# A graph network on one core: the order of work inside a step of the attention layers

### What does this kernel compute?

```python
def gat_layer(x, W, al, ar, b, src, dst):          # x: 6250 x 256, 4 heads of 64
    z = (x @ W).reshape(n, HEADS, ODIM)
    el = sum(z * al, axis=-1); er = sum(z * ar, axis=-1)
    e = leaky_relu(el[src] + er[dst], 0.2)
    e_max = segment_max(e, dst)
    ex = exp(e - e_max[dst])
    denom = segment_sum(ex, dst)
    out = segment_sum(z[src] * (ex / denom[dst])[:, :, None], dst)
    return elu(out + x + b)
```

### What does the change do?

Only the order inside a step changes. On VectorE the rest of the maximum of group `v + 1` and its differences come right after the window's sums; node work, picks and the scores of `v + 2` come last. On TensorE the transpose of the maximum goes ahead of the second half of the row sums, and `block_er` behind them. On ScalarE the exponentials of `v + 1` are taken in the middle of step `v`, after the scaling of `v`, and the copy of the next indices goes behind that scaling.

```diff
--- before.py
+++ after.py
@@ -1604,16 +1604,12 @@
             for v in range(2):
                 copy_hotT(v)
 
-            def step(quad, r, ahead):
-                v = quad * 4 + r
-                u = r % 2
+            def exponentials(v, r, u):
                 act.wait_ge(diff_ready, v + 1)
                 nc.scalar.activation(numerators(r), lanes(diff[u]), ACT.Exp).then_inc(ex_ready, 1)
                 nc.scalar.activation(fac[u][:, :], fd[u][:, :], ACT.Exp).then_inc(ex_ready, 1)
-                if ahead >= 2:
-                    copy_hotT(v + 2)
-                if ahead >= 4:
-                    group = stage_sources(nc, act, m, v + 4, idx[r], idx_ready)
+
+            def scale_odd_rows(v, r):
                 act.wait_ge(ex_ready, v * 2 + 2)
                 for k in range(3, G, 2):
                     for h in range(HEADS):
@@ -1621,6 +1617,19 @@
                         ins = nc.scalar.activation(head_rows(r, k, h), head_rows(r, k, h), ACT.Copy,
                                                    scale=zg[r][:, at:at + 1])
                 ins.then_inc(rows_act_ready, 1)
+
+            exponentials(0, 0, 0)
+
+            def step(quad, r, ahead):
+                v = quad * 4 + r
+                u = r % 2
+                if ahead >= 2:
+                    copy_hotT(v + 2)
+                scale_odd_rows(v, r)
+                if ahead >= 4:
+                    group = stage_sources(nc, act, m, v + 4, idx[r], idx_ready)
+                if ahead >= 1:
+                    exponentials(v + 1, (r + 1) % 4, 1 - u)
                 act.wait_ge(part_summed, v + 5)
                 act.wait_ge(summed, v + 1)
                 nc.scalar.copy(sums, ps_part[:, 0:D + HEADS]).then_inc(sums_ready, 1)
@@ -1806,11 +1815,11 @@
                     hand_back(v + 1)
                 if ahead >= 2:
                     spread_er(v + 2)
+                if ahead >= 1:
+                    transpose_max(v + 1)
+                tile_sums(v, r, 1).then_inc(part_summed, 1)
                 if ahead >= 3:
                     block_er(v + 3, (r + 3) % 4, quad * 16 + (16 if r == 0 else 32))
-                tile_sums(v, r, 1).then_inc(part_summed, 1)
-                if ahead >= 1:
-                    transpose_max(v + 1)
                 if r == 0:
                     spread(quad)
                 if r >= 2 and layer == 0:
@@ -2018,28 +2027,26 @@
                 scale_first(v - 1, 1 - u, base)
                 scale_rows(r, 1, 2).then_inc(rows_scaled, 1)
                 add_window(v - 1, 1 - u, base)
+                if r < 3:
+                    slot.base = load_base(dve, m, v)
+                if ahead >= 1:
+                    into_tiles(v + 1, 1 - u)
+                    finish_tiles(v + 1, 1 - u)
+                if ahead >= 3:
+                    one_hots(v + 3, (r + 3) % 4)
+                if ahead >= 1:
+                    differences(v + 1, 1 - u)
                 if r == 0:
                     denominators(slot.n, quad, quad * 4 + 2)
                 if r == 2:
                     elu(quad)
                 if r == 3 and layer == 1:
                     output(quad, quad * 16 + 16)
-                if ahead >= 3:
-                    one_hots(v + 3, (r + 3) % 4)
                 node_picks(v, r)
-                if ahead >= 1:
-                    into_tiles(v + 1, 1 - u)
                 if ahead >= 3:
                     place_er(v + 3)
-                if ahead >= 1:
-                    finish_tiles(v + 1, 1 - u)
                 if ahead >= 2:
                     scores(v + 2, (r + 2) % 4, quad * 128 + (128 if r < 2 else 256))
-                if r < 3:
-                    slot.base = load_base(dve, m, v)
-                if ahead >= 1:
-                    differences(v + 1, 1 - u)
-                if ahead >= 2:
                     within_tiles(v + 2, u, quad * 64 + ((r + 2) // 2 + 1) * 32)
                 if r == 0:
                     node_state(slot.n, quad, quad * 16 + 16)
```

### What did one profiled run look like?

One profiled execution on the slowest core, in us unless ns is written; L12 is line 12 of the kernel. 1 busy time (PEld: TensorE's weight loads), 2 busy tenths in 40 slices (PEclk: granted clock), 3 DMA queues, 4 the chain that ended last, 5 costly groups with the idle time before them and its releaser, 6 DMA issues. The chain is left out here.

```text
span 3581.1 us, 78762 instructions
## 1 busy us (share of the span) xinstructions
PE 2940.5 (82%) x20620; PEld 1859.4 (52%) x20621; DVE 2437.4 (68%) x7011; ACT 1547.5 (43%) x5526; POOL 2663.6 (74%) x2630
## 2 busy tenths in 40 slices
PE   7788888888888678888888888876888888888887
PEld 5555555555555445555555555544555545445544
DVE  7677777778777466666666666655666666666666
ACT  5323333333333245555555555543444444444444
POOL 7677777777777477777777777737777777777774
PEclk9889898989898755555555555555555555555555
DMA  7444444444444344444444444434444444444443
GB/s 246 144 128 127 128 129 126 132 126 127 130 128 129 102 115 118 119 119 121 119 122 119 119 119 120 119 85 117 119 119 119 119 119 119 125 123 119 119 119 92
DMA packets 241742, 442.79 MB, mean 124 GB/s; under 512 B 83665, under 2 KB 134933, under 8 KB 241567
## 3 DMA queue, kind: packets, MB, share of 16 engines
q0 software_dynamic: 119808, 334.13, 34.0%
q1 hardware_dynamic: 121887, 108.14, 9.8%
HBM read 381.95 MB, written 60.10 MB: 123 GB/s over the span
## 5 line engine op out<-in xcount | busy, mean ns | idle before, releaser
L1657 POOL DMA_INDIRECT nodes<-z_rows,scratch x1664 | 1750.3, 1052 | 589.7 <-issue 492.6
L1101 POOL DMA_INDIRECT scratch<-h_rows,scratch x832 | 839.4, 1009 | 264.6 <-issue 245.4
L1621 ACT ACTIVATE nodes<-nodes 128x64 f32<-128x64 f32 x2496 | 617.7, 334 | 0.1
L1733 PE MATMUL ge_part<-nodes,scratch 128*32 128x260 f32 x3328 | 455.8, 641 | 85.4 <-DVE nodes L1923 84.7
L1923 DVE TENSOR_TENSOR nodes<-nodes 128x1024 f32<-128x1024 f32 (+1 forms) x416 | 336.9, 810 | 125.2 <-ACT nodes L1611 64.5
L1626 ACT COPY scratch<-ge_part 128x260 f32<-128x260 f32 x208 | 78.0, 375 | 759.4 <-PE ge_part L1733 759.4
L1145 PE MATMUL ce_part<-nodes,scratch 128*32 128x128 f32 (+1 forms) x6656 | 315.8, 338 | 77.4 <-DVE nodes L1251 77.1
L1251 DVE TENSOR_TENSOR nodes<-ce_w,scratch 128x768 f32<-128x768 f32 x416 | 377.0, 948 | 0.0
L1125 PE MATMUL ce_w<-fc_sb,scratch 64*128 64x256 f32 x1664 | 273.1, 453 | 96.7 <-ACT scratch L1020 96.7
L1877 DVE TENSOR_TENSOR scratch<-nodes,ge_er 128x32 f32<-128x32 f32 x208 | 39.5, 190 | 392.6 <-DMA nodes<-z_rows,scratch 392.6
L1145 PEld LDWEIGHTS ce_part<-nodes,scratch 128*32 128x32 f32 x6656 | 202.4, 122 | 185.7 <-DVE nodes L1251 94.0
(11 more groups left out here) (267 smaller groups left out, 5126.9 us busy)
## 6 DMA issues: line engine op xcount, KB each, us to landing
nodes<-z_rows,scratch POOLq DMA_INDIRECT x1664
nodes<-hT SPq DMA_DIRECT2D x56, 256.0 KB
scratch<-h_rows,scratch POOLq DMA_INDIRECT x832
z_rows<-scratch SPq DMA_DIRECT2D x28, 264.0 KB
z_rows<-nodes SPq DMA_DIRECT2D x28, 264.0 KB
hT<-scratch SPq DMA_DIRECT2D x28, 256.0 KB
hT<-nodes SPq DMA_DIRECT2D x28, 256.0 KB, 3.0
nodes<-x_rows SPq DMA_DIRECT2D x28, 256.0 KB
```

The source lines that it names most:

```text
L1101: nc.gpsimd.indirect_dma_start(xg[u][:, i * D:(i + 1) * D], None, m.h_rows, bass.IndirectOffsetOnAxis(ap=idx[r][:, k:k + 1], axis=0)).then ...
L1621: ins = nc.scalar.activation(head_rows(r, k, h), head_rows(r, k, h), ACT.Copy, scale=zg[r][:, at:at + 1])
L1657: nc.gpsimd.indirect_dma_start(zg[r][:, k * ZW:(k + 1) * ZW], None, m.z_rows[layer], bass.IndirectOffsetOnAxis(ap=idx[r][:, k:k + 1], axis ...
L1733: ins = nc.tensor.matmul(ps_part[j * TW:(j + 1) * TW, 0:D + HEADS], one_hot(r, k), zg[r][:, k * ZW:k * ZW + D + HEADS], start=(q == 0), st ...
```

### How long did it take before?

| | |
|---|---|
| time, median of 3 runs | 3578.75 us (3573.66 to 3584.14) |
| the profiled execution: own time, span | 3582.86 us, 3581.1 us |
| busy share of the span: TensorE, VectorE, ScalarE, GpSimd | 82%, 68%, 43%, 74% |
| gathers of the GAT layers (line 1657) | 1,664, from 1241.1 to 3542.1 us; 949 / 953 / 1946 ns (least, median, most) |
| those gathers, busy in all, idle before them | 1750.3 us, 589.7 us |
| VectorE at line 1877 (scores) waiting for gathered rows | 392.6 us, 183 times |
| chain of work that ended last | GpSimd 19%, issue 11%, of the span |
| granted TensorE clock, mean | 0.639 of full speed |

### Did it help?

The edit cost 0.58% of the run time.

The changed kernel takes 3601.31 us (median of 8 runs, 3596.76 to 3606.71) against 3580.56 us before (median of 8 runs, 3573.66 to 3584.14): a ratio of 1.0058, 95% interval 1.0047 to 1.0069. It is slower by 20.7 us. The profiled execution took 3600.78 us, its span 3599.0 us.

The account below looks back on a forecast made before the run. The prediction took GpSimd's gathers to bound both layers, 10.81 us a step over 208 steps. Only the layers' ends would shorten, 3 us in all: 3,579 - 3 = 3,576 us, range 3,556 to 3,592 us.

Parts of the forecast that it names:

- GpSimd sets the pace in both layers, at a rate that the other engines' load does not change: Both graph-attention layers: GpSimd's gathers set the time, 148 in 200 us in a stretch of each, 1.351 us a gather.
- The exponentials leave the wait for the gathered rows behind, and that gains nothing, since GpSimd waits for no buffer: Each step: exponentials run ahead of the 3.75 us wait for a gather's landing; row buffers free earlier, but GpSimd needs none.
- The wait at the scores becomes longer: VectorE's scores in each step: their wait for a gather's landing merely grows; no size given.
- Each layer's end gets shorter, 3 us in all: After each layer's last gather: a difference (0.20 us), exponentials (0.26 us) and hand-overs leave the tail, 1 to 2 us a layer.
- If VectorE's instructions stretch the gathers, their order hardly matters, since GpSimd has a gather under way nearly always: Gathers, usually 0.95 us, some longer, like one of 1.41 us: VectorE's new order hardly matters; called the loosest point.
- The strongest way to a slower end: One more gather of every second step stretched by 0.46 us: 48 us, about 3,625 us; slower by over 0.3%: chance 0.16.

### Why was the prediction wrong?

The main cause of the 20.7 us: the new order makes VectorE hold up GpSimd's gathers for longer. A gather that meets a VectorE instruction with two SBUF inputs, such as the scaling (the one that multiplies the gathered rows by their factors, 1.2 us a step), or the picks (a short comparison that marks nodes), lasts until 0.83 us after that instruction's end. Beyond 953 ns a gather, the median in both kernels, the 1,664 gathers were held for 164.5 us before and 187.1 us after the change: 22.6 us more, while GpSimd's idle time did not grow (589.7 and 588.3 us). That GpSimd sets the pace and that held time is what matters is shown by taking it away: with the scaling's factors read from PSUM the scaling held no gather, and the changed kernel fell to 3499.4 us, the old one to 3467.7 us. With the operands of the other comparisons in PSUM as well, held time fell to 0.7 us in the new order and 3.5 in the old, and the new order took 3468.8 us; the old one took 3496.9 us. By then GpSimd waited for row sums in both (78.0 and 89.8 us), so these two times do not compare the orders by held time alone.

- *GpSimd sets the pace in both layers, at a rate that the other engines' load does not change.* The first half was right: in the changed kernel no wait ahead of a gather is over 0.3 us outside the start of a layer. The second half was read too far from two stretches that happened to agree at 148 gathers in 200 us; with another order layer 0 does 145.
- *The exponentials leave the wait for the gathered rows behind, and that gains nothing, since GpSimd waits for no buffer.* Right in the measured kernel: VectorE's scaling had waited 64.5 us for exponentials, and no longer does, and no time came of it. With the held time gone, GpSimd did wait for sums, and there the dependency may count. *The wait at the scores becomes longer* was wrong: it fell from 392.6 us to 251.1 us, as the node work and the picks now stand ahead of it; that costs and gains nothing.
- *Each layer's end gets shorter, 3 us in all.* It did not: from the last gather's start to the end of the span it is 39.0 us before and 39.5 us after, and the pause between the layers' gathers is 45.4 and 45.1 us.
- *If VectorE's instructions stretch the gathers, their order hardly matters, since GpSimd has a gather under way nearly always.* This is the step that failed. What counts is not whether a gather is under way but where in it the instruction falls. In the kernel before, scalings held only gathers that started inside them. The new order makes two pairs in which an instruction next in line behind a running one also held gathers that had started before it. With the exponentials early, the scaling follows the scans of the maximum without a gap also in the third of the four steps of a turn, where it had waited about 1.25 us: 72 gathers were held for 98.3 us in this way, up to 1.5 us each, 46 of them in that step, and none before. And the picks follow the node work's reciprocal of 1.74 us: 52 gathers, 31.7 us, and none before. Against them stand 81.6 us less behind scalings already running, 28.0 us less behind the one-hots (another comparison) and 5.9 us less behind running picks; one scan holds 9.8 us more. What is left over fell on layer 0 alone (84.6 to 108.3 us held; 79.9 to 78.8 in layer 1).
- *The strongest way to a slower end: one more gather of every second step stretched by 0.46 us, 48 us, about 3,625 us.* The direction and the place were right, the way was not: no more gathers were stretched (329 over 1.00 us before, 316 after), but each for longer (by 0.50 us on average before, 0.59 after), 22.6 us in all. At a chance of 16% for a slower end it was rated too low, and the range ended at 3,592 us, below this case, though the profile showed what was needed: gathers of 1.3 to 1.8 us, and beside each a VectorE instruction ending 0.83 us before it.

With ScalarE's list put back alone the kernel took 3589.7 us at 173.8 us held: the scaling seldom followed the scans at once (5 gathers held that way), and half of the loss went. But layer 0 kept its 106.3 us, since running scalings caught the gathers there instead. The picks behind the reciprocal kept 32.5 us. So the sum of the held time is shown to be the loss; which share each pair has in the 20.7 us is not shown, since every hold shifts the gathers behind it.

### What carries over to other kernels?

Where GpSimd issues gathers back to back, its instructions' own time is not a constant: take the median, call the rest held time, and look what VectorE was running when each long one ended, here 0.83 us before. Count as costly not VectorE's busy time but its instructions with two SBUF inputs, and look also at those that stand directly behind another instruction: two such pairs held gathers early here, three others did not. Reading one operand from PSUM was worth 102 to 113 us here, against a loss of 21 us by all of the reordering. A shorter path between engines shows in the time only when the engine that sets the pace waits for it.

### What did the runs show of the hardware that was not expected?

- A VectorE instruction that was next in line behind a running one held a gather that started well before it: up to 0.43 us before a scaling behind the scans (46 gathers of the changed kernel, 0.36 to 0.43 us ahead, held 1.45 to 1.50 us), and up to 1.57 us before the picks behind a 1.74 us reciprocal (held 1.62 us, with the factors in PSUM). Alone, these scans (one input in PSUM) and the reciprocal held nothing. It was not so in three other pairs. Behind the copy that clears sums, 26 gathers that started about 0.35 us before the scaling lost at most 0.07 us (kernel before). Behind the sum of the node work (line 1966 after), 26 gathers that started 0.24 to 0.30 us before the scaling lost nothing. And in the old order a subtraction with two SBUF inputs (line 849) stands behind the same reciprocal: of the gathers that began inside the reciprocal, 53 before and 71 with the factors in PSUM, none was held. Why is open. One of them in the kernel before:

```profile
3010.63 1.74 DVE L1948 RECIPROCAL nodes<-nodes 4x256 f32<-4x256 f32 x1
...
3011.16 0.95 POOL L1657 DMA_INDIRECT nodes<-z_rows,scratch  x1 [0.30 <-issue]
...
3012.30 0.10 DVE L849 TENSOR_TENSOR scratch<-scratch 128x8 f32<-128x8 f32 x1
```

- For a scaling that starts after a gap the start decides, almost to the instant: in the changed kernel 37 gathers that began up to 1 us before such a scaling, and 10 that began up to 0.03 us after its start, lost nothing; 3 that began 0.05 to 0.07 us after it were held for 1.03 to 1.05 us.
- A scaling of 128x1024 with one input in PSUM took 1.18 to 1.22 us and one with both in SBUF 1.19 to 1.28 us; the move to PSUM cost VectorE nothing.
